# Full attention's first scores on four banks without fillers, own orders for both ends of the local stack, and later clears on GpSimd

## The chip, the cores and the metric

One program runs on all 8 cores of a Trainium2 chip, two cores for each of four batches; the cores exchange nothing. The metric is the device time of the slowest core in microseconds (us), from runs of the whole program.

## The reference

The input `x` has the shape 4 x 1024 x 128. Two blocks follow each other, each a normalisation and then two branches that are added to `x`.

```python
xn = _layernorm(x, axis=-1)
x = x + _L0_attn_ref(xn, ...) + _L0_ffn_ref(xn, ...)     # causal attention, 16 heads of 64; one 8-bit product
xn = _layernorm(x, axis=-1)
x = x + _L1_attn_ref(xn, ...) + _L1_ffn_ref(xn, ...)     # full attention, 16 heads of 8; the local stack
```

`_L1_ffn_ref` is the local stack: six layers over 1024 tokens, each with an attention in windows of 32 tokens (each window sees itself and the one before it, queries and keys are normalised, rotated and scaled) and a gated feed-forward of width 341. Both halves of a layer first shift half of the channels by one token.

## The kernel before, in words

A core computes all 1024 tokens of its batch up to the second normalisation, and from there the 640 rows (five tiles of 128) that it owns. The phases follow one another: load, first normalisation, causal attention (to 330 us on core 1), a turn that puts the core's own tiles first, second normalisation with the projections of full attention (`norm1_phase`, L603), full attention (`full_attention_phase`, L873), the local stack (`local_phase`, L1292), output.

**Second normalisation.** VectorE normalises two groups of four tiles (L698); TensorE transposes each group (L762) and multiplies it with the projection weights (L774, L775). The transposes of the second group stand on TensorE ahead of the first group's projections. GpSimd computes the two reciprocal roots and then clears the staging buffers of full attention (L742 to L748), three large memsets and four small ones.

**Full attention.** Heads are handled in eight pairs ("duos"). For each duo TensorE first computes 20 blocks of scores of 128 x 512 (pieces F0 to F19, L1007), whose row maxima VectorE takes (D0 to D19, L1091); a maximum over these (MR, L1095) goes through GpSimd into a staged operand (L965, L967), which TensorE transposes (R2, L1059) and ScalarE copies. Only then can the duo's second scores start (S, L1021), whose exponentials ScalarE takes (L1126) and which TensorE multiplies with the values (V, L1033). Each engine runs its own list of pieces with offsets (`FA_TENSOR` and its fellows); in the steady part the first scores of one duo lie beside the second scores of the duo before it. The first duo has nothing beside it. There TensorE issues fillers, matmuls of 256 columns whose result nobody reads (`keep_busy`, L42): four behind each F of duo 0, ten ahead of its R2 and eight ahead of its S0. An F goes to one of two PSUM banks (`FA_BANK`, r % 2), and waits until the reduction of the F two before it is done; banks 0 to 3 belong to the second scores.

**Local stack.** The stream has 30 steps (six layers by five tiles). A step is cut into pieces, and a piece has a place in a row of each engine's list with an offset: row c issues piece p of step c + offset. The lists `LO_TENSOR`, `LO_SCALAR`, `LO_VECTOR`, `LO_POOL` and `LO_SYNC` (L1196 on) hold one row for the whole stream, and pieces of steps that don't exist are left out at its ends. Of the pieces this text names X (transpose of the tile, L1530), K0, K1, Q0, Q1 (projections, L1537), V0, V1 (L1542), RA (rotation's sum on GpSimd, L1431), U (scaling of queries and keys on GpSimd, L1454), TQ, TK (their transposes, L1547), Z (probabilities by values, L1588), NZ (their normalisation, L1673), O (output projection, L1603), MID (first residual, L1681), SD (a DMA that shifts half of the channels), ST (statistics of the feed-forward's normalisation, L1684), E (last product, L1619) and OUT (second residual, L1703). `LO_BANK` gives each PSUM piece a bank, and `lo_before` derives from the order on TensorE whom a piece must wait for before it takes its bank.

Of the kernel before, what the change touches and what calls it, by code (L numbers as in the profile page):

```python
# [604 lines left out]
def norm1_phase(nc, keep):  # L605
# [4 lines left out]
    with ExitStack() as ctx:  # L610
# [55 lines left out]
        with nc.Block() as block:  # L666
# [60 lines left out]
            def _(pool):  # L727
# [13 lines left out]

                pool.memset(keep.stage[:], 0.0).then_inc(keep.stage_cleared, 1)  # L742
# [105 lines left out]

def fa_before():

    last, before = {}, {}
    for c in range(FA_FIRST, FA_LAST + 1):
        for piece, off in FA_TENSOR:
            use = fa_use(piece)
            if use and 0 <= c + off < FA_DUOS:
                before[use, c + off] = last.get(FA_BANK[use])
                last[FA_BANK[use]] = (use, c + off)
    return before
# [7 lines left out]
def full_attention_phase(nc, keep):  # L866
# [12 lines left out]
    with ExitStack() as ctx:  # L879
# [13 lines left out]
        S_BANK, G_BANK, Z_BANK = 0, 4, 7  # L893
# [22 lines left out]
        def shared(piece):  # L916

            return ps[:, G_BANK + FA_BANK[piece], :]
# [10 lines left out]
        with nc.Block() as block:  # L929
# [52 lines left out]
            def _(pe):  # L982
# [14 lines left out]
                def do(n, slot, piece):  # L997
                    s = slot % 2
                    if piece[0] == "F":
# [7 lines left out]
                        pe.matmul(shared(fa_use(piece)), rows1[s][o, t * P:(t + 1) * P], colT[slot][o, half * HALF_SEQ:(half + 1) * HALF_SEQ],  # L1007
                                  start=True, stop=True).then_inc(f_filled, 1)
                        if n == 0:
                            keep_busy(pe, keep, ps[:, S_BANK], 4)  # L1010
                    elif piece[0] == "S":
                        u = int(piece[1:])
                        j, half = u // 2, u % 2
                        if u == 0:
                            if n == 0:
                                keep_busy(pe, keep, ps[:, S_BANK], 8)
# [19 lines left out]
                    elif piece == "BK":  # L1036
                        pe.wait_ge(zT_copied, n + 1)
                        bank_free(n, piece)
                        for t in range(QT):
                            for half in range(2):  # L1040
                                lo, hi = max(t * P, half * HALF_Q), min((t + 1) * P, (half + 1) * HALF_Q)
                                if lo < hi:
                                    o = slice(2 * VC * half, 2 * VC * (half + 1))
                                    last = pe.matmul(shared(piece)[lo - t * P:hi - t * P, t * 2 * VC:(t + 1) * 2 * VC],
                                                     zT[:, lo - half * HALF_Q:hi - half * HALF_Q], keep.ident[:, o], start=True, stop=True)
                        last.then_inc(back_filled, 1)
                    else:
                        if piece == "R2":
                            if n == 0:
                                keep_busy(pe, keep, ps[:, S_BANK], 10)  # L1050
# [7 lines left out]
                        for t in range(TILES if side else QT):  # L1058
                            last = pe.transpose(shared(piece).bitcast(BF16)[:, t * P:(t + 1) * P],  # L1059
# [23 lines left out]
            def _(dve):  # L1083

                def do(n, slot, piece):
                    s = slot % 2
                    if piece[0] == "D":
# [3 lines left out]
                        dve.tensor_reduce(row_max[:, s, t, k, half:half + 1], shared(piece), AX.X, ALU.max).then_inc(reduced, 1)  # L1091
# [4 lines left out]
                    else:  # L1096
                        z = shared("BK")[:, 0:QT * 2 * VC].rearrange("p (a c) -> p a c", c=VC)
# [18 lines left out]
            def _(act):  # L1116

                def do(n, slot, piece):
# [13 lines left out]
                    else:  # L1132
# [3 lines left out]
                        act.copy(dst[:], shared(k).bitcast(BF16)[:, 0:SEQ if k == "C" else Q_ROWS]).then_inc(operand_copied[k], 1)  # L1136
# [8 lines left out]
def build(nc, dram, out):  # L1145
    with ExitStack() as ctx:
# [28 lines left out]
        with ExitStack() as c1:  # L1175
# [38 lines left out]
LO_POOL = [("RT", -4), ("RA1", 0), ("KP", -2), ("RA0", 0), ("CL", 0), ("TB", -1), ("NW", 0), ("YB", -4), ("RA3", 0),
           ("RA2", 0), ("U0", 0), ("U1", 0)]

LO_SYNC = [("VB", 0), ("W2", -1), ("SD", -2), ("W3", -1), ("W0", 0), ("W1", 0)]

LO_FIRST, LO_LAST = 0, STREAM - 1 + 5
# [653 lines left out]
```

## Time and profile before

| what | us |
|---|---|
| median of 3 runs (1120.65 to 1126.5) | 1121.35 |
| the profiled execution, its own time | 1119.31 |
| its span (slowest core, core 1) | 1117.5 |
| spans of all cores | 1094.9 to 1117.5 |
| TensorE busy on core 1 | 991.7 (89%) |
| VectorE busy | 860.2 (77%) |
| ScalarE busy | 671.7 (60%) |
| GpSimd busy | 414.6 (37%) |

The page shows the slowest core. A busy TensorE is not TensorE at its peak, since its matmuls are pipelined and their ends are modelled, and the engine runs at the granted share of its clock: 1.00 is 2.4 GHz, 0.50 is 1.2 GHz. The page's line of the granted clock by 40 slices shows where that falls: on core 1 it is lowest, 5 tenths, in the slice from 363 to 391 us.

### The profile page before, as it was taken

To read this page: it belongs to the slowest core of one execution; us is meant where nothing else is said; L and a number is where in the kernel's file an instruction comes from. 1 tells how busy PE (TensorE), PEld (TensorE's weight loads), DVE (VectorE), ACT (ScalarE), POOL (GpSimd) and SP (SyncE) were. 2 spreads that over 40 slices of the span, in tenths; PEclk is the share of its full clock that TensorE was granted. 3 is DMA by queue.
4 is the path that set the end of the run, shared out by engine and by line. 5 is a ranking of instruction groups with operands and counts; after the bars stand their busy time and mean duration, and the time that the engine had idled before them with its cause. 6 is when DMAs were issued, how large, how long until landed. Compare 5 with 4: busy or idle time off the path is not lost. (4 is left out here: it accounts for less than half of the span.)

```text
span 1117.5 us, 34102 instructions; the slowest of 8 cores (1094.9 to 1117.5 us)
## 1 busy us (share of the span) xinstructions
PE 991.7 (89%) x13485; PEld 652.5 (58%) x13485; DVE 860.2 (77%) x1669; ACT 671.7 (60%) x1328; POOL 414.6 (37%) x621
## 2 busy tenths in 40 slices
PE   1799999999966999998789998999999899899974
PEld 0465666666645333433356677667677667676764
DVE  4688888888846468882778798889888888888842
ACT  1465555655522057786546776768677777677653
POOL 2000000000005021213667577676657576666610
PEclk9999999999987589999889999999999999999995
DMA  4000000000000102200122232423333333332210
GB/s 104 1 1 1 1 1 2 1 1 1 1 1 16 58 29 70 70 25 1 48 68 68 54 100 76 119 75 102 87 94 86 92 92 89 86 96 72 56 43 13
DMA packets 47497, 55.89 MB, mean 50 GB/s; under 512 B 12654, under 2 KB 26732, under 8 KB 47340
## 3 DMA queue, kind: packets, MB, share of 16 engines
q1 hardware_dynamic: 47340, 53.71, 17.7%
q8 instruction: 109, 1.79, 0.6%
q14 instruction: 48, 0.39, 0.1%
HBM read 20.91 MB, written 0.33 MB: 19 GB/s over the span
## 5 line engine op out<-in xcount | busy, mean ns | idle before, releaser
L1431 POOL TENSOR_TENSOR lo_rot<-lo_by_cos,lo_by_sin 128x512 f32<-128x512 f32 x120 | 151.6, 1273 | 60.9 <-DVE lo_by_sin L1647 60.8
L1091 DVE TENSOR_REDUCE fa_row_max<-fa_ps 128x1 f32<-128x512 f32 x160 | 104.3, 687 | 34.8 <-PE fa_ps L1007 33.3
L1537 PE MATMUL lo_ps<-lo_wqk,lo_xT 128*128 128x512 f32 x240 | 118.1, 635 | 2.9 <-ACT lo_xT L1719 2.3
L563 ACT ACTIVATE ca_prob<-ca_ps,ca_neg_max 128x256 f32<-128x256 f32 (+7 forms) x128 | 93.8, 738 | 40.5 <-DVE ca_neg_max L509 39.8
L735 POOL TENSOR_SCALAR n_var<-n_meanvar 128x4 f32<-128x4 f32 x2 | 0.5, 226 | 312.2 <-DVE n_meanvar L688 312.2
L1454 POOL TENSOR_TENSOR lo_unit<-lo_rot,lo_rnorm 128x1024 f32<-128x1024 f32 x60 | 112.8, 1900 | 0.0
L1126 ACT ACTIVATE fa_prob<-fa_ps 128x640 f32<-128x640 f32 x128 | 83.9, 713 | 22.1 <-PE fa_ps L1021 18.4
L1645 DVE TENSOR_TENSOR lo_by_cos<-lo_ps,lo_tables 128x512 f32<-128x512 f32 x120 | 80.5, 671 | 21.1 <-ACT lo_square L1723 20.0
L469 PE MATMUL ca_ps<-ident,ca_prob 128*128 128x128 f32 x576 | 86.4, 286 | 7.1 <-DVE ca_prob L525 3.2
L469 PEld LDWEIGHTS ca_ps<-ident,ca_prob 128*128 128x128 f32 x576 | 65.3, 144 | 44.4 <-issue 18.9
L509 DVE TENSOR_REDUCE ca_neg_max<-ca_ps 128x2 f32<-128x256 f32 (+3 forms) x64 | 86.9, 1358 | 2.2
L1537 PEld LDWEIGHTS lo_ps<-lo_wqk,lo_xT 128*128 128x128 f32 x240 | 45.4, 201 | 71.9 <-issue 61.4
L459 PE MATMUL ca_ps<-ca_colT,ca_rowT 64*128 64x512 f32 (+3 forms) x384 | 78.8, 522 | 7.3 <-ACT ca_prob L563 7.1
L1723 ACT ACTIVATE lo_square<-lo_ps 128x512 f32<-128x512 f32 x120 | 68.7, 596 | 23.4 <-PE lo_ps L1537 22.0
L1651 DVE TENSOR_REDUCE lo_sumsq<-lo_square 128x8 f32<-128x512 f32 x120 | 75.7, 673 | 0.0
L516 DVE COPY ca_probT<-ca_ps 128x512 f32<-128x512 f32 x80 | 50.6, 632 | 24.5 <-PE ca_ps L469 24.0
L572 ACT COPY ca_probT<-ca_ps 128x512 f32<-128x512 f32 (+1 forms) x80 | 43.6, 545 | 42.7 <-PE ca_ps L469 42.7
L481 PE MATMUL ca_ps<-ca_probT,ca_val 128*64 128x256 f32 (+1 forms) x640 | 67.5, 361 | 1.4 <-DVE ca_probT L516 0.9
L1547 PEld LDWEIGHTS lo_ps<-ident,lo_unit 128*128 128x128 f32 x480 | 54.9, 141 | 21.3 <-issue 18.2
L1547 PE MATMUL lo_ps<-ident,lo_unit 128*128 128x128 f32 x480 | 62.4, 273 | 4.2 <-POOL lo_unit L1454 2.4
L1588 PE MATMUL lo_ps<-lo_vblocks,lo_probT 64*32 64x64 f32 x3840 | 48.1, 225 | 18.9 <-issue 18.9
L1542 PE MATMUL lo_ps<-lo_wv,lo_xT 128*128 128x512 f32 x120 | 63.1, 607 | 1.0 <-issue 1.0
(179 smaller groups left out, 2237.0 us busy)
## 6 DMA issues: line engine op xcount, KB each, us to landing
lo_vblocks<-lo_vrows SPq DMA_DIRECT2D x180, 128.0 KB, 2.4
lo_vblocks<-lo_vrows SPq DMA_DIRECT2D x120, 64.0 KB, 2.1
lo_wqk<-in_Wqk SPq DMA_DIRECT2D x48, 128.0 KB, 3.0
lo_wv<-in_Wv SPq DMA_DIRECT2D x24, 128.0 KB, 2.8
lo_wo<-in_Wo SPq DMA_DIRECT2D x24, 128.0 KB, 2.5
lo_w<-in_W SPq DMA_DIRECT2D x12, 170.5 KB
l_wqkv<-in_l_w SPq DMA_DIRECT2D x3, 512.0 KB, 10.9
ff_shifted<-y_mid SPq DMA_DIRECT2D x30, 31.8 KB
```

Source lines behind the costliest of these rows:

```text
L459: last = pe.matmul(sc[:, h, k:e], rowT[par][r, t * P:(t + 1) * P], colT[par][r, k:e], start=True, stop=True)
L469: last = pe.transpose(ps[:, T_BANK + g % 2, k * P:(k + 1) * P], prob[:, (TILES * n + t) % 3, h, j * P:(j + 1) * P], keep.ident[:])
L509: dve.tensor_reduce(neg_max[:, t, :], sc[:, :, 0:(t + 1) * P], AX.X, ALU.max, negate=True).then_inc(max_done, 1)
L563: last = act.activation(prob[:, (TILES * n + t) % 3, h, 0:(t + 1) * P], sc[:, h, 0:(t + 1) * P], ACT.Exp, bias=neg_max[:, t, h:h + 1], acc ...
L1091: dve.tensor_reduce(row_max[:, s, t, k, half:half + 1], shared(piece), AX.X, ALU.max).then_inc(reduced, 1)
L1126: act.activation(prob[:, j % 2, :, half * HALF_Q:(half + 1) * HALF_Q], ps[:, S_BANK + 2 * (u % 2):S_BANK + 2 * (u % 2) + 2, 0:HALF_Q], ACT ...
L1431: pool.tensor_tensor(rot[:, g].rearrange("p h d -> p (h d)"), by_cos[:, g], by_sin[:, g], ALU.add).then_inc(rot_done[g], 1)
L1454: pool.tensor_tensor(unit[:, a:b].rearrange("p c h d -> p (c h) d"), rot[:, a:b].rearrange("p c h d -> p (c h) d"), rnorm[:, s, 8 * a:8 * ...
L1537: pe.matmul(bank, tokens, wqk[ls][:, col:col + 512], start=True, stop=True).then_inc(qk_mm[c], 1)
L1547: last = pe.transpose(bank[:, j * P:(j + 1) * P], c[:, j * P:(j + 1) * P], keep.ident[:])
L1645: dve.tensor_tensor(oc, src, table(0, 0, LOC_HD), ALU.mult).then_inc(rot_parts[g], 1)
L1651: dve.tensor_reduce(sumsq[:, s, 8 * g:8 * g + 8], square[:, g].rearrange("p (h d) -> p h d", d=LOC_HD), AX.X, ALU.add).then_inc(sumsq_done ...
```

## The change

GpSimd waits for all eight normalised tiles before it clears. In full attention the three sorts of fillers of duo 0 go (the 16 ahead of everything stay), and F0 to F19 of duo 0 take banks 0 to 3 in turn, which the second scores use only after the last of these reductions; other duos keep two banks. In the local stack each engine gets three lists instead of one, for the first rows, the middle and the last rows, the banks are dealt anew, and `lo_sequence` walks the three lists and issues a piece only when its step is the next one of that piece.

```diff
                 for g in range(GROUPS_):
                     root(g)
 
+                pool.wait_ge(xn_done, TILES)
                 pool.memset(keep.stage[:], 0.0).then_inc(keep.stage_cleared, 1)
...
+def fa_bank(use, n):
+
+    if n == 0 and use[0] == "D":
+        return int(use[1:]) % 4
+    return 4 + FA_BANK[use]
...
-        S_BANK, G_BANK, Z_BANK = 0, 4, 7
+        S_BANK, Z_BANK = 0, 7
...
-                        pe.matmul(shared(fa_use(piece)), rows1[s][o, t * P:(t + 1) * P], colT[slot][o, half * HALF_SEQ:(half + 1) * HALF_SEQ],
+                        pe.matmul(shared(fa_use(piece), n), rows1[s][o, t * P:(t + 1) * P], colT[slot][o, half * HALF_SEQ:(half + 1) * HALF_SEQ],
                                   start=True, stop=True).then_inc(f_filled, 1)
-                        if n == 0:
-                            keep_busy(pe, keep, ps[:, S_BANK], 4)
...
-                            if n == 0:
-                                keep_busy(pe, keep, ps[:, S_BANK], 8)
                             pe.wait_ge(operand_copied["R2"], n + 1)
...
-                            if n == 0:
-                                keep_busy(pe, keep, ps[:, S_BANK], 10)
                             pe.wait_ge(parts_done, n + 1)
...
-LO_FIRST, LO_LAST = 0, STREAM - 1 + 5
...
+LO_FIRST, LO_HEAD, LO_TAIL, LO_LAST = -10, 6, 25, STREAM + 20
...
+def lo_sequence(orders):
+
+
+    done = {piece: 0 for piece, off in orders[1]}
+    for order, first, last in zip(orders, (LO_FIRST, LO_HEAD - 10, LO_TAIL - 10), (LO_HEAD, LO_TAIL, LO_LAST)):
+        for c in range(first, last):
+            for piece, off in order:
+                if c + off == done[piece] and c + off < STREAM:
+                    done[piece] += 1
+                    yield piece, c + off
...
-                stream(do, LO_TENSOR)
+                stream(do, (LO_TENSOR_HEAD, LO_TENSOR, LO_TENSOR_TAIL))
```

What this moves shows in the built order of instructions. First TensorE at the start of full attention; L1059 are the transposes R1 and C of duo 0, L1007 the pieces F, L47 the fillers. Before, each F is followed by four fillers:

```order
L1059 MATMUL fa_ps<-identb,fa_stage 128x128 x13
L1007 MATMUL fa_ps<-fa_colT,fa_rows_0 128x512
L47 MATMUL fa_ps<-identb 128x256 x4
L1007 MATMUL fa_ps<-fa_colT,fa_rows_0 128x512
L47 MATMUL fa_ps<-identb 128x256 x4
```

Now (L1062 are the transposes, L1016 the pieces F, L1026 the second scores) no filler stands between them:

```order
L1062 MATMUL fa_ps<-identb,fa_stage 128x128 x13
L1016 MATMUL fa_ps<-fa_colT,fa_rows_0 128x512 x14
L1062 MATMUL fa_ps<-identb,fa_stage 128x128 x5
L1016 MATMUL fa_ps<-fa_colT,fa_rows_0 128x512 x3
L1062 MATMUL fa_ps<-identb,fa_stage 128x128 x8
L1016 MATMUL fa_ps<-fa_colT,fa_rows_0 128x512 x3
L1016 MATMUL fa_ps<-fa_colT,fa_rows_1 128x512 x3
L1062 MATMUL fa_ps<-identb,fa_stage 128x128 x5
L1016 MATMUL fa_ps<-fa_colT,fa_rows_1 128x512 x3
L1026 MATMUL fa_ps<-fa_rows_0,fa_colT 128x320 x2
```

The 20 first scores of duo 0 (14 + 3 + 3) now follow each other but for the transposes of duo 1, and the second scores follow the R2 transposes (the last x5) with three F of duo 1 between.

Second, TensorE in the head of the local stack, around the tile transpose X of step 3 (`y_in`). Before, Z of step 0 (L1588) stands ahead of it:

```order
L1556 MATMUL lo_ps<-lo_mask,identb 128x512 x2
L1568 MATMUL lo_ps<-lo_kT,lo_qT 32x64 x64
L1588 MATMUL lo_ps<-lo_vblocks,lo_probT 32x64 x64
L1530 MATMUL lo_ps<-ident,y_in 128x128
L1542 MATMUL lo_ps<-lo_wv,lo_xT 128x512
L1537 MATMUL lo_ps<-lo_wqk,lo_xT 128x512 x4
```

Now (X is L1575, V is L1587, K and Q are L1582, Z is L1633):

```order
L1613 MATMUL lo_ps<-lo_kT,lo_qT 32x64 x64
L1620 MATMUL lo_ps<-ident,lo_prob 128x128 x4
L1575 MATMUL lo_ps<-ident,y_in 128x128
L1587 MATMUL lo_ps<-lo_wv,lo_xT 128x512
L1582 MATMUL lo_ps<-lo_wqk,lo_xT 128x512
L1633 MATMUL lo_ps<-lo_vblocks,lo_probT 32x64 x64
L1582 MATMUL lo_ps<-lo_wqk,lo_xT 128x512 x2
```

X, V0 and K0 of the new step have moved ahead of Z of step 0, and the last projection and the transposes of the steps before (L1592, L1620, L1640) are mixed.

Third, VectorE in a middle row, from the residual MID (`y_mid`) on. Before:

```order
L1681 TENSOR_TENSOR y_mid<-lo_ps,y_in 128x128
L1703 TENSOR_TENSOR y_in<-lo_ps,ff_yb 128x128
L1655 TENSOR_REDUCE lo_row_max<-lo_ps 128x16
L1658 TENSOR_TENSOR lo_diff<-lo_ps,lo_row_max 128x2x8x64
L1673 TENSOR_TENSOR lo_zrows<-lo_ps,lo_rden 128x8x64
L1684 BN_STATS ff_stats<-y_mid 128x6
L1685 BN_STATS ff_stats<-ff_shifted 128x6
L1687 BN_AGGR ff_meanvar<-ff_stats 128x2
L1673 TENSOR_TENSOR lo_zrows<-lo_ps,lo_rden 128x8x64
L1645 TENSOR_TENSOR lo_by_cos<-lo_ps,lo_tables 128x512
```

Now:

```order
L1726 TENSOR_TENSOR y_mid<-lo_ps,y_in 128x128
L1748 TENSOR_TENSOR y_in<-lo_ps,ff_yb 128x128
L1700 TENSOR_REDUCE lo_row_max<-lo_ps 128x16
L1703 TENSOR_TENSOR lo_diff<-lo_ps,lo_row_max 128x2x8x64
L1729 BN_STATS ff_stats<-y_mid 128x6
L1730 BN_STATS ff_stats<-ff_shifted 128x6
L1732 BN_AGGR ff_meanvar<-ff_stats 128x2
L1718 TENSOR_TENSOR lo_zrows<-lo_ps,lo_rden 128x8x64
L1690 TENSOR_TENSOR lo_by_cos<-lo_ps,lo_tables 128x512
L1691 TENSOR_TENSOR lo_by_sin<-lo_ps,lo_tables 128x8x32
L1692 TENSOR_TENSOR lo_by_sin<-lo_ps,lo_tables 128x8x32
L1718 TENSOR_TENSOR lo_zrows<-lo_ps,lo_rden 128x8x64
```

The statistics of the feed-forward (BN_STATS, which read the shifted channels that the SD DMA brings after MID) have moved ahead of the first NZ (`lo_zrows`), and the second NZ has moved behind the first rotation (`lo_by_cos`, `lo_by_sin`).

## Rows read from the trace of the kernel before

**Rows 1.** Spans and granted clock of two of the eight cores.

```profile
core 1: 1117.5 us, clock 0.953
...
core 7: 1097.8 us, clock 0.975
```

**Rows 2.** Stages of core 1: us; busy PE, PEld, DVE, ACT, POOL; clock; DMA.

```profile
366.40:404.10 37.70, 36.13 (x142) 15.18 (x142) 17.88 (x27) 2.40 (x3) 2.92 (x15) 0.55 0.05 15
404.10:524.50 120.40, 115.79 (x1101) 44.63 (x1099) 90.31 (x155) 96.89 (x155) 26.61 (x97) 1.00 0.16 45
...
531.50:626.00 94.50, 81.08 (x1462) 52.93 (x1463) 73.45 (x142) 55.38 (x110) 66.16 (x80) 0.93 0.22 59
626.00:1058.00 432.00, 410.39 (x7978) 301.78 (x7978) 374.25 (x764) 312.02 (x600) 284.81 (x374) 0.99 0.32 88
```

**Rows 3.** The same view of core 7: its first scores.

```profile
366.40:389.80 23.40, 22.14 (x144) 11.34 (x144) 17.73 (x27) 2.40 (x3) 2.96 (x15) 1.00 0.09 30
```

**Rows 4.** Timeline, core 1, second normalisation: start, duration, engine, line, [idle before].

```profile
337.03 1.11 DVE L698 TENSOR_SCALAR n_xn<-xq,n_meanvar,n_rstd 128x128 f32<-128x128 f32 x4 [0.30 <-POOL n_rstd L737]
...
338.26 3.51 POOL L742 MEMSET fa_stage<- 128x4096 bf16 x1
338.35 5.01 DVE L698 TENSOR_SCALAR n_xn<-xq,n_meanvar,n_rstd 128x128 f32<-128x128 f32 x4 [0.20 <-POOL n_rstd L737]
...
344.31 1.06 PE L774 MATMUL n_ps<-n_wqkv,n_xT 128*128 128x256 f32 x2
...
347.66 0.60 PE L774 MATMUL n_ps<-n_wqkv,n_xT 128*128 128x256 f32 x2
```

**Rows 5.** Timeline, core 1, first scores and what follows them.

```profile
366.36 0.37 PE L1007 MATMUL fa_ps<-fa_colT,fa_rows 64*128 64x512 bf16 x1 [1.19 <-ACT fa_colT L1136]
...
378.02 1.04 PE L47 MATMUL fa_ps<-identb 128*128 128x256 bf16 x4
...
396.08 0.69 DVE L1091 TENSOR_REDUCE fa_row_max<-fa_ps 128x1 f32<-128x512 f32 x1 [0.81 <-PE fa_ps L1007]
...
398.88 2.32 PE L47 MATMUL fa_ps<-identb 128*128 128x256 bf16 x10
...
403.18 1.05 PE L47 MATMUL fa_ps<-identb 128*128 128x256 bf16 x8
...
404.16 0.31 PE L1021 MATMUL fa_ps<-fa_rows,fa_colT 64*128 64x320 bf16 x2
...
404.72 3.08 DVE L1091 TENSOR_REDUCE fa_row_max<-fa_ps 128x1 f32<-128x512 f32 x5 [0.72 <-PE fa_ps L1007]
```

**Rows 6.** Groups by line, core 1, from 366.4 to 404.1 us.

```profile
L47 PE MATMUL fa_ps<-identb 128*128 128x256 bf16 x98 | 23.6, 397 | 0.0
L1091 DVE TENSOR_REDUCE fa_row_max<-fa_ps 128x1 f32<-128x512 f32 x26 | 17.7, 691 | 22.7 <-PE fa_ps L1007 22.6
```

**Rows 7.** Timeline, core 1, head of the local stack.

```profile
543.86 2.50 POOL L1431 TENSOR_TENSOR lo_rot<-lo_by_cos,lo_by_sin 128x512 f32<-128x512 f32 x2
...
554.98 3.67 PE L1537 MATMUL lo_ps<-lo_wqk,lo_xT 128*128 128x512 f32 x8
...
570.52 0.37 PE L1588 MATMUL lo_ps<-lo_vblocks,lo_probT 64*32 64x64 f32 x2 [1.97 <-issue]
...
570.83 0.47 PE L1530 MATMUL lo_ps<-ident,y_in 128*128 128x128 f32 x1
...
572.80 5.10 PE L1537 MATMUL lo_ps<-lo_wqk,lo_xT 128*128 128x512 f32 x8
```

**Rows 8.** Waits of VectorE, core 1, 626 to 1040 us: total us, times, longest.

```profile
DVE y_mid L1681 <- PE lo_ps L1603: 11.5, 18, 0.9
DVE y_in L1703 <- PE lo_ps L1619: 10.4, 22, 0.9
...
DVE ff_stats L1684 <- DMA ff_shifted<-y_mid: 5.7, 14, 0.6
DVE lo_zrows L1673 <- PE lo_ps L1588: 4.7, 8, 0.9
```

More of the change, by code:

```diff
@@ L855, in fa_before @@
             if use and 0 <= c + off < FA_DUOS:
-                before[use, c + off] = last.get(FA_BANK[use])
-                last[FA_BANK[use]] = (use, c + off)
+                bank = fa_bank(use, c + off)
+                before[use, c + off] = last.get(bank)
+                last[bank] = (use, c + off)
     return before
@@ new lines @@
+LO_SCALAR_TAIL = [("CTK1", -1), ("SQ3", 0), ("FC", -4), ("CZ1", -3), ("CZ0", -3), ("RN", 0), ("G", -4), ("CT1", -2),
+                  ("CV0", 0), ("XC", 1), ("CV1", 0), ("EX", -1), ("SQ1", 1), ("SQ0", 1), ("CTK0", 0), ("CTQ0", 0),
+                  ("CT0", -1), ("SQ2", 1), ("CTQ1", 0)]
+LO_VECTOR_HEAD = [("MID", -40), ("ROT2", -29), ("SUM3", -36), ("NO", -40), ("ST", -24), ("ROT1", -19), ("PR", -28),
+                  ("OUT", -37), ("NZ1", -19), ("ROT3", -21), ("ROT0", -13), ("SM", -10), ("SUM0", -41), ("DN", -60),
+                  ("NZ0", -27), ("SUM1", -36), ("SUM2", -22)]
@@ new lines @@
+LO_VECTOR = [("MID", -4), ("OUT", -5), ("SM", -2), ("ST", -4), ("NZ0", -3), ("ROT1", 0), ("NZ1", -3), ("SUM0", 0),
+             ("ROT0", 0), ("NO", -4), ("SUM2", 0), ("SUM1", 0), ("SUM3", 0), ("ROT2", 0), ("ROT3", 0), ("DN", -2),
+             ("PR", -4)]
+LO_VECTOR_TAIL = [("ST", -6), ("NZ1", -5), ("NZ0", -5), ("ROT1", -2), ("ROT0", -2), ("NO", -6), ("SUM0", -2), ("SUM2", -2),
+                  ("SUM1", -2), ("SUM3", -2), ("ROT3", -2), ("ROT2", -2), ("PR", -6), ("MID", -5), ("DN", -4), ("OUT", -6),
+                  ("SM", -3)]
@@ L1225, in lo_before @@
+def lo_sequence(orders):
[6 more added lines that the diff above has]
+                    yield piece, c + off
 def lo_before():
     last, before = {}, {}
-    for c in range(LO_FIRST, LO_LAST + 1):
-        for piece, off in LO_TENSOR:
-            if piece in LO_BANK and 0 <= c + off < STREAM:
-                before[piece, c + off] = last.get(LO_BANK[piece])
-                last[LO_BANK[piece]] = (piece, c + off)
+    for piece, n in lo_sequence((LO_TENSOR_HEAD, LO_TENSOR, LO_TENSOR_TAIL)):
+        if piece in LO_BANK:
+            before[piece, n] = last.get(LO_BANK[piece])
+            last[LO_BANK[piece]] = (piece, n)
@@ L1372, in stream @@
         def stream(do, order):
-            for c in range(LO_FIRST, LO_LAST + 1):
-                for piece, off in order:
-                    n = c + off
-                    if 0 <= n < STREAM:
-                        do(n // QT, n % QT, n, piece, int(piece[-1]) if piece[-1].isdigit() else 0)
+            for piece, n in lo_sequence(order):
+                do(n // QT, n % QT, n, piece, int(piece[-1]) if piece[-1].isdigit() else 0)
         with nc.Block() as block:
@@ L1481, in do @@
                         lo.make_table(pool, l + 1, t)
-                stream(do, LO_POOL)
+                stream(do, (LO_POOL_HEAD, LO_POOL, LO_POOL_TAIL))
             @block.tensor
@@ L1705, in _ @@
                 dve.wait_ge(constants, 16 * CONSTANTS)
-                stream(do, LO_VECTOR)
+                stream(do, (LO_VECTOR_HEAD, LO_VECTOR, LO_VECTOR_TAIL))
             @block.scalar
```

57 lines of the change are left out of this document (35 added, 22 removed).

## The prediction, before the result was known

> **What bounds the kernel now.** I read the spans of the cores first, then busy time by stage of the slowest core and of an undisturbed one, then the timelines of the stages that the change touches, and last what VectorE waits for in the steady local stack. The kernel's time is that of its slowest core, and this is core 1, 19.7 us behind core 7 at a lower mean clock [rows 1]. The stage tables show where most of that arises: from the first F of duo 0 to the first S, core 1 takes 37.7 us at a granted clock of 0.55, core 7 takes 23.4 us at 1.00 [rows 2, 3]. So 14.3 of the 19.7 us are lost in one short stage whose pace hangs on the clock. The reader should see why: TensorE is busy there for 36.13 of 37.70 us, but 23.6 us of that are 98 fillers, while VectorE, which has 26 reductions to do, is busy for 17.88 us and idle for 22.6, waiting for F [rows 2, 6]. At half clock four fillers take 1.04 us [rows 5] and stand in front of the next F on the same engine: the fillers set the pace. After this stage full attention runs with TensorE busy 115.79 of 120.40 us, and the steady local stack with TensorE at 410.39 and VectorE at 374.25 of 432.00 us [rows 2]: two engines close to full, so an order there can only trade small waits.
>
> **The clears (normalisation 2).** The first four normalised tiles take 1.11 us; the next four take 5.01 us, and they begin 0.09 us after GpSimd's clear of 3.51 us has begun [rows 4]. The change makes the clear wait for these tiles, so I take 5.01 - 1.11 = 3.9 us off. It lies on the path: the transposes of these tiles stand ahead of the first projections on TensorE. What is late next are GpSimd's own clears, which now begin where the tiles end; but they run beside the projections, and GpSimd is not needed until the first rotation is done. Bounds: if the projections, begun sooner, all run at the low level, a pair of 256 columns takes 1.06 instead of 0.60 us [rows 4] in up to six more pairs (and half as much again for their 128-column parts), which eats nearly all of it: 0 to -4.5 us. I take -3.9, since the rows differ in nothing but the clear.
>
> **The first scores.** Without fillers and with four banks, F runs ahead of VectorE, and the reductions follow at VectorE's pace: five in 3.08 us, so (3.08 - 0.69)/4 = 0.60 us each [rows 5]. An F takes 0.37 us at full clock; at half clock four fillers, 1,024 columns, took 1.04 us [rows 5], so the 512 columns of an F take about 0.52 us, still under 0.60. VectorE thus sets the pace at either level. The last of 20 reductions starts 0.4 + 19 x 0.60 = 11.8 us after the first F. From there to the first S it took 404.16 - 396.08 = 8.1 us, with ten fillers (2.32 us) and eight (1.05) in it [rows 5]; both go, 4.7 stay. Sum 16.5 us instead of 37.8 (366.36 to 404.16): -21.3 on core 1, -6.9 on core 7. Bounds: at best the 4.7 shrinks by another 1 us (-22.3); at worst the stage is no shorter than core 7's 23.4 (-14.4).
>
> **The clock behind it.** Nothing keeps TensorE busy now while VectorE sets the pace, so I expect every core to enter the second scores at 1.2 GHz, where core 1 entered them at 1.00 [rows 2]. Such an entry has a price in the trace: four projections of the local stack took 5.10 us where they take 3.67 at full clock [rows 7], +1.4 us, and TensorE returned by itself. I take +2 for the denser stage here; bounds 0 and +7 (five such entries).
>
> The Trainium skill, page "TensorE: Matmul & The Clock Gate", section "A second HAM failure mode: psum-queue depth-cycling", speaks against removing fillers: it tells of a kernel whose matmuls went round the PSUM banks and left the engine idle for moments often enough that the clock swung between its two levels, at a loss. By that rule the 20 first scores would run low on every core; the sum would still be the one above, since VectorE sets their pace. The trace agrees only in part: the clock swung here with the fillers in place, 0.55 on core 1 against 1.00 on core 7 [rows 2, 3].
>
> **Head of the local stack.** Steps 0 to 5 are a chain of latencies in a fixed row. Before X of step 3 stands Z of step 0, whose last two matmuls came after 1.97 us without any; X started at 570.83, and the projections behind it ran at the low level, 5.10 us against 3.67 [rows 7]. Now X, V0 and K0 of step 3 go ahead of Z. I credit 1.4 us for the projections at full clock, half as much, 0.7, for V (two matmuls of the same size beside their four), and 2.3 for X itself (the gap of 1.97 us and the 0.31 from its end to X; the rest of Z, which X no longer waits for either, I leave out). Before U of step 0 stand two sums on GpSimd, 2.50 us [rows 7]; now one of them comes sooner, 1.25 us earlier for U. That is 5.65; I take -7, with a small part of the same at X of steps 4 and 5, where the order changes alike. Bounds: -12 (all of it at one more X), +2 (a new wait of the size of Z's gap).
>
> **Middle and tail.** The rows are nearly the same pipeline. Against: the statistics now come before the first NZ, which takes 0.7 us off the cover of the SD transfer, and VectorE already waited 14 times there, 5.7 us in some 23 rows [rows 8]: up to +0.6 us a row. For: the waits for Z at NZ, 4.7 us (0.2 a row), go, and a VectorE that arrives later at MID and OUT finds O and E done: these waits are 11.5 + 10.4 us, 0.95 a row [rows 8]. The two cancel roughly; I take 0, bounds +0.6 and -0.95 on about 25 rows, +15 and -24. In the tail MID waits for the feed-forward of the step before in both orders: 0.
>
> **The sum**, on the profiled execution (1119.3 us of its own, span 1117.5): 1119.3 - 3.9 - 21.3 + 2 - 7 + 0 = **1089 us**. By the same steps core 7 ends at 1097.8 - 3.9 - 6.9 + 2 - 7 = 1082.0 in span against core 1's 1087.3, so core 1 still sets the time. The median of the runs shown is 2.0 us above this execution; I don't add that, since the spread between executions comes largely from the stage that no longer depends on the clock.
>
> **The rivals.**
> - *The middle rows get longer.* The SD wait of 0.6 us a row is not absorbed. For: 14 waits there already. Against: 0.95 us a row of slack at MID and OUT. Time 1089 + 15 = 1104.
> - *The middle rows get shorter.* VectorE's MID and OUT waits go altogether: 1089 - 24 = 1065. Against: O and E stand behind the same products in the new order.
> - *The clock stays low: slower.* Place: full attention after the first scores. For: on core 1 the clock came back only at the ten fillers ahead of R2 and S0, which go. Against: the projections of normalisation 2 fell from 1.06 to 0.60 us a pair with no filler before them [rows 4], so a stream of matmuls alone brings it back, and full attention is such a stream. Price: eight duos in 120.40 us are 15 us each, with TensorE busy 14.5 of it [rows 2]; at half clock each costs up to 14.5 us more. The other terms gain 32.2, so it decides from 2.2 duos at the low level; with all eight, 1087 + 116 = 1203.
> - *The change does less than it says.* The four banks give nothing and the first scores keep core 7's 23.4 us: 1089 + 6.9 = 1096.
>
> **How the numbers follow.** The forecast (1077 to 1101, the middle within 0.5 us a row) has 0.58; longer rows 0.15; shorter rows 0.17; banks that give nothing 0.05; the clock that stays low 0.05. The range 1069 to 1106 takes in the forecast, the longer rows, the fewer gains in banks, and most of the shorter rows; outside it lie the low clock and the end of the shorter rows. A measurement of this kernel can tell about 0.5% from no change, so faster means under 1115.7 us: all cases but the low clock, less 0.01 for several bounds at their bad ends at once, 0.94. Of the low clock's 0.05 and this 0.01, 0.02 land within 0.5%, 0.04 slower.
>
> **What would show it.** Right: the second four tiles in about 1.1 us; from the first F to the first S about 16.5 us on all cores, with VectorE's waits for F gone from 22.6 us to a few; the spans of the cores closer together; X of step 3 ahead of Z of step 0, and X of step 6 some 7 us earlier after X of step 0; SD waits at ST up, MID and OUT waits down. Wrong: a granted clock well under 1.00 between the first S and the last V; a middle row over 0.5 us off; a core that is late for another reason than its first scores.

## The result and the profile after

The changed kernel takes **1093.47 us** (median of four runs, 1088.85 to 1114.39) against 1121.0 us for the kernel before in the same comparison: ratio 0.975, 95% interval 0.970 to 0.980. The forecast was 1089 us in a range of 1069 to 1106. The profiled execution took 1091.54 us. In some executions a few cores run part of the way at a lower granted clock (0.81 in a stretch of e1); such totals (here 1114.39) are left out of the ratios, but two of the four behind e1's ratio are of this kind, and the means below leave out four cores of e1 from its local stack on. Below I read stages, as means over the cores of a profiled execution, rather than totals.

The spans of the cores, which were 1094.9 to 1117.5 us, now lie within 8 us [rows 1]:

```profile
core 1: 1088.8 us, clock 0.961
core 2: 1082.4 us, clock 0.966
core 3: 1089.8 us, clock 0.960
```

The second normalisation, timeline of core 1 [rows 4]. The second group of four tiles takes as long as the first, and GpSimd's clear follows it:

```profile
339.27 1.11 DVE L698 TENSOR_SCALAR n_xn<-xq,n_meanvar,n_rstd 128x128 f32<-128x128 f32 x4 [0.20 <-POOL n_rstd L737]
...
340.45 3.51 POOL L743 MEMSET fa_stage<- 128x4096 bf16 x1 [1.21 <-DVE n_xn L698]
341.14 0.55 PEld L775 LDWEIGHTS n_ps<-n_wqkv,n_xT 128*128 128x128 f32 x2
341.35 1.06 PE L775 MATMUL n_ps<-n_wqkv,n_xT 128*128 128x256 f32 x2
```

The stages of core 1 [rows 2] (us; busy TensorE, weight loads, VectorE, ScalarE, GpSimd; clock; DMA): first F to first S, then to the end of full attention, X of step 0 to X of step 6, and 432 us of the steady local stack.

```profile
363.68:379.58 15.90, 12.71 (x45) 3.65 (x45) 14.86 (x26) 2.40 (x3) 1.88 (x10) 0.55 0.23 79
379.58:502.00 122.42, 118.19 (x1100) 44.82 (x1100) 91.68 (x157) 97.23 (x155) 27.66 (x102) 0.97 0.15 44
508.90:598.60 89.70, 79.13 (x1335) 51.74 (x1335) 70.23 (x140) 55.03 (x109) 63.58 (x80) 0.93 0.23 62
598.60:1030.60 432.00, 405.31 (x8105) 298.07 (x8104) 358.74 (x766) 315.84 (x599) 289.83 (x374) 1.00 0.33 88
```

The first scores took 37.7 us on core 1 and take 15.9 at the same low clock. The timeline of core 1 [rows 5, 6] shows why: twenty reductions without a break, 0.60 us each, and TensorE waiting for VectorE where VectorE had waited for TensorE.

```profile
364.08 12.05 DVE L1094 TENSOR_REDUCE fa_row_max<-fa_ps 128x1 f32<-128x512 f32 x20 [3.43 <-PE fa_ps L1016]
...
365.43 5.38 PE L1016 MATMUL fa_ps<-fa_colT,fa_rows 64*128 64x512 bf16 x9 [0.21 <-DVE fa_row_max L1094]
```

The head of the local stack on core 1, timeline of TensorE [rows 7]: L1613 are the products of queries and keys of step 1, L1575 is X of step 3, L1587 its V0.

```profile
542.36 1.20 PE L1613 MATMUL lo_ps<-lo_kT,lo_qT 64*32 64x64 f32 x101
545.92 0.53 PE L1613 MATMUL lo_ps<-lo_kT,lo_qT 64*32 64x64 f32 x27 [2.36 <-issue]
546.38 1.11 PE L1620 MATMUL lo_ps<-ident,lo_prob 128*128 128x128 f32 x4
547.29 0.42 PE L1575 MATMUL lo_ps<-ident,y_in 128*128 128x128 f32 x1
547.50 1.91 PE L1587 MATMUL lo_ps<-lo_wv,lo_xT 128*128 128x512 f32 x2
```

X of step 3 comes 38.35 us after X of step 0, where it came after 39.30. A pause of 2.36 us that nothing in the profile explains ("issue") stands ahead of it again, and V0 still runs at the low level, 1.91 us.

The waits of VectorE on core 1 in 414 us of the steady rows [rows 8] (total us, times, longest):

```profile
DVE ff_stats L1729 <- DMA ff_shifted<-y_mid: 24.5, 20, 1.7
DVE y_mid L1726 <- PE lo_ps L1648: 14.3, 19, 0.8
DVE lo_sumsq L1696 <- ACT lo_square L1768: 11.9, 20, 1.9
DVE y_in L1748 <- PE lo_ps L1664: 7.6, 20, 0.4
...
DVE lo_zrows L1718 <- PE lo_ps L1633: 0.2, 1, 0.2
```

The wait for the shifted channels at ST grew from 5.7 to 24.5 us, 0.8 us a row. What became shorter shows in the groups by line. First the kernel before, core 1, 626 to 1040 us, then the change, 598 to 1012 us (busy us, mean ns): the first half of the feed-forward's normalisation.

```profile
L1692 DVE TENSOR_SCALAR ff_xn<-y_mid,ff_meanvar,ff_rstd 128x64 f32<-128x64 f32 x23 | 26.0, 1132 | 0.0
```

```profile
L1737 DVE TENSOR_SCALAR ff_xn<-y_mid,ff_meanvar,ff_rstd 128x64 f32<-128x64 f32 x23 | 8.0, 350 | 3.3 <-POOL ff_rstd L1514 3.3
```

And a wait on TensorE that was 0.3 us before, and is in no forecast of mine: projections that take the bank of a Z must wait for the NZ behind ST (waits of TensorE, same stretch).

```profile
PE lo_ps L1582 <- DVE lo_zrows L1718: 15.2, 16, 1.5
```

### The profile page after: what moved, and what is told of

The parts are those of the page before. It is cut to its first block and busy times, and to the rows that moved or that the text cites. A ratio compares the mean times of both kernels' runs of the same rounds, so it can differ in the third digit from the quotient of the medians.

```text
span 1089.8 us, 33908 instructions; the slowest of 8 cores (1082.4 to 1089.8 us)
## 1 busy us (share of the span) xinstructions
PE 966.3 (89%) x13387; PEld 637.0 (58%) x13387; DVE 835.5 (77%) x1669; ACT 676.1 (62%) x1328; POOL 416.5 (38%) x621
## 5 line engine op out<-in xcount | busy, mean ns | idle before, releaser
L1582 PE MATMUL lo_ps<-lo_wqk,lo_xT 128*128 128x512 f32 x240 | 129.0, 648 | 18.1 <-DVE lo_zrows L1718 14.7
L1094 DVE TENSOR_REDUCE fa_row_max<-fa_ps 128x1 f32<-128x512 f32 x160 | 102.7, 685 | 16.7 <-PE fa_ps L1016 15.0
L1768 ACT ACTIVATE lo_square<-lo_ps 128x512 f32<-128x512 f32 x120 | 72.3, 603 | 41.0 <-PE lo_ps L1582 40.8
L1696 DVE TENSOR_REDUCE lo_sumsq<-lo_square 128x8 f32<-128x512 f32 x120 | 77.9, 677 | 18.6 <-ACT lo_square L1768 18.5
L1592 PEld LDWEIGHTS lo_ps<-ident,lo_unit 128*128 128x128 f32 x480 | 57.3, 144 | 34.2 <-issue 33.5
L1582 PEld LDWEIGHTS lo_ps<-lo_wqk,lo_xT 128*128 128x128 f32 x240 | 41.4, 200 | 58.7 <-DVE lo_zrows L1718 28.5
L1592 PE MATMUL lo_ps<-ident,lo_unit 128*128 128x128 f32 x480 | 65.0, 277 | 4.5 <-POOL lo_unit L1499 3.6
L1016 PE MATMUL fa_ps<-fa_colT,fa_rows 64*128 64x512 bf16 x160 | 56.7, 421 | 6.9 <-DVE fa_row_max L1094 4.9
L525 DVE TENSOR_SCALAR ca_prob<-ca_prob,ca_rden 128x256 f32<-128x256 f32 (+7 forms) x128 | 60.8, 517 | 2.3
## 6 DMA issues: line engine op xcount, KB each, us to landing
l_wqkv<-in_l_w SPq DMA_DIRECT2D x3, 512.0 KB, 10.7
```

What stands on the lines that cost most here:

```text
L1582: pe.matmul(bank, tokens, wqk[ls][:, col:col + 512], start=True, stop=True).then_inc(qk_mm[c], 1)
L1592: last = pe.transpose(bank[:, j * P:(j + 1) * P], c[:, j * P:(j + 1) * P], keep.ident[:])
L1696: dve.tensor_reduce(sumsq[:, s, 8 * g:8 * g + 8], square[:, g].rearrange("p (h d) -> p h d", d=LOC_HD), AX.X, ALU.add).then_inc(sumsq_done ...
```

## The experiments

Means over eight cores of each profiled execution, in us, from the starts of these instructions: second four tiles to first F; first F to first S (its range where cores differ); first S to last V; X of step 0 to X of step 6; X of step 0 to MID of step 5; MID of step 5 to MID of step 25; X of step 0 to the end. The last column is the ratio to the kernel before on the same chip, with its interval.

| run | tiles to F | F to S | S to V | X0 to X6 | X0 to MID5 | MID5 to MID25 | X0 to end | ratio |
|---|---|---|---|---|---|---|---|---|
| before | 28.2 | 28.5 (23.4 to 37.8) | 119.8 | 93.3 | 144.0 | 361.3 | 583.3 | 1 |
| the change | 24.5 | 15.9 | 122.2 | 89.3 | 141.7 | 361.5 | 580.3 | 0.975 (0.970 to 0.980) |
| e1 | 28.1 | 18.95 | 121.9 | 93.0 | 145.3 | 360.1 (cores 2 to 5) | | 0.987 (0.976 to 0.998) |
| e2 | 28.2 | 30.8 (23.4 to 37.8) | 119.8 | 88.2 | 142.0 | 361.2 | 578.9 | 0.988 (0.978 to 0.998) |
| e3 | 28.1 | 15.9 | 121.8 | 88.5 | 141.0 | 360.1 | 577.7 | 0.974 (0.960 to 0.988) |
| e4 | 24.6 | 15.9 | 121.9 | 89.5 | 138.9 | 351.5 | 567.0 | 0.960 (0.951 to 0.970) |
| e5 | 24.6 | 23.4 | 119.8 | 88.5 | 142.0 | 362.4 | 579.4 | 0.976 (0.968 to 0.984) |
| e6 | 24.7 | 24.7 | 122.3 | 86.2 | 139.8 | 362.4 | 578.7 | 0.978 (0.969 to 0.987) |
| e7 | 24.4 | 15.9 | 122.3 | 95.6 | 148.9 | 364.1 | 590.4 | 0.980 (0.971 to 0.988) |
| e8 | 24.6 | 15.9 | 122.0 | 89.6 | 140.7 | 356.0 | 573.4 | 0.967 (0.960 to 0.974) |
| e10 | 24.5 | 15.9 | 122.1 | 90.2 | 139.8 | 348.4 | 564.8 | 0.958 (0.950 to 0.965) |
| e11 | 28.2 | 32.4 (23.4 to 37.8) | 119.8 | 93.9 | 144.7 | 362.1 | 585.3 | 0.997 (0.994 to 1.001) |
| e12 | 24.6 | 15.9 | 122.1 | 89.4 | 139.4 | 345.9 | 562.2 | 0.954 (0.947 to 0.961) |
| e13 | 24.5 | 15.9 | 122.1 | 90.6 | 141.2 | 347.1 | 565.2 | 0.960 (0.959 to 0.961) |

**e1: the fillers out, two banks kept.**

```diff
--- before
-                        if n == 0:
-                            keep_busy(pe, keep, ps[:, S_BANK], 4)
...
-                                keep_busy(pe, keep, ps[:, S_BANK], 8)
...
-                                keep_busy(pe, keep, ps[:, S_BANK], 10)
```

> The kernel before, with the three sorts of fillers of duo 0 taken out and nothing else; first scores keep two banks. Theory (fillers set the pace of that stage, banks only add the rest): with two banks an F waits for the reduction two before it, so a pair takes 0.60 us of reduction, about 0.2 of hand-over, an F of 0.39 to 0.60 and 0.2 of hand-over, 1.4 to 1.6 us for two or 0.70 to 0.80 each instead of 0.60; first F to first S 18 to 20 us on all cores alike instead of 23.4 to 37.8, and the slowest core about 1099. Rival 1 (the banks make most of it): the stage stays at 22 us or more. Rival 2 (two banks are enough): 15.9 us as in the change, slowest core about 1096.

Measured 18.95 us on every core. The row of core 1's first scores:

```profile
365.28:384.23 18.95, 14.69 (x45) 3.99 (x45) 15.81 (x26) 2.40 (x3) 1.88 (x10) 0.55 0.12 35
```

So of core 1's 21.9 us the fillers made 18.9 and the banks, once the fillers were gone, 3.05 (the clears have no part in it: e3, with four banks and the early clears, takes 15.9 too); the spread of the cores in this stage ended with the fillers. The theory held in size; "the banks make most of it" and "two banks are enough" both fell. The fastest of its four runs took 1102.45 us, against about 1099 thought.

**e5: fillers kept, on four banks.**

```diff
+                        if n == 0:
+                            keep_busy(pe, keep, ps[:, Z_BANK], 4)
...
+                                keep_busy(pe, keep, ps[:, Z_BANK], 8)
...
+                                keep_busy(pe, keep, ps[:, Z_BANK], 10)
```

> The change with all three sorts of fillers of duo 0 back (4 behind each F, 10 ahead of R2, 8 ahead of S0), written to bank 7 so that the four banks stay. Together with the kernel before, the change and the run without fillers on two banks this fills a table of fillers by banks. Theory (the fillers alone hang the stage on the clock): 20 times an F and four fillers, 0.6 to 0.7 us at full clock and 1.5 at half, and the fillers ahead of R2 and S0: 20 to 23.4 us on cores at 1.00, 35 to 38 us on cores near 0.55, so cores apart by some 15 us again; first S to last V 119.8 us on all. Rival (four banks free the stage from the clock whatever stands between): under 20 us on all cores.

The pace at full clock came as the theory had it, but its cores apart by 15 us did not, nor the rival's 20 us. All eight cores took 23.38 us, at full clock:

```profile
361.47:384.85 23.38, 21.82 (x142) 11.23 (x143) 17.73 (x27) 2.40 (x3) 2.95 (x15) 1.00 0.13 33
```

The fillers do set the pace (23.4 against 15.9), but the clock held on all cores, and the second scores then took 119.8 us. F to S and S to V together: 143.2 here, 138.1 in the change. Keeping the clock was worth 2.4 us and cost 7.5. Why it held here, and not on five cores of the kernel before (24.9 to 37.8 us), is open: this kernel differs from it in the banks and in the later clears, which no run takes apart with the fillers in place. In the kernel before the clock fell on core 1 at the second group of fillers, before any F could have waited for a bank.

**e6: a few fillers.** One behind each F, six ahead of R2, six ahead of S0, in bank 7.

> The change with a few fillers in bank 7: one behind each F of duo 0, six ahead of R2, six ahead of S0. The second scores of the change begin at the low level of the clock and take 122 us to the last V instead of 119.8. Theory (one filler is too little to hold the clock, and at the low level it makes an F with filler longer than a reduction): an F of 0.39 to 0.60 and a filler of 0.26 against 0.60, stage 17.5 to 20 us instead of 15.9, first S to last V 120 to 122, so no gain or a loss of 1 to 3 us. Rival (it holds the clock): stage 16 to 17 us at 1.00, first S to last V 119.8, 1 to 2 us gained.

Direction right, size worse than thought: 24.7 us instead of 17.5 to 20, and the second scores began low all the same.

```profile
362.11:386.75 24.64, 23.07 (x78) 7.85 (x78) 17.60 (x27) 2.40 (x3) 3.38 (x16) 0.54 0.21 53
```

The timeline of TensorE on core 1 has three pairs at full clock without a pause between them, and then the fall in the middle of the fourth (shown from the third pair on):

```profile
363.17 0.39 PE L1016 MATMUL fa_ps<-fa_colT,fa_rows 64*128 64x512 bf16 x1
363.49 0.28 PE L47 MATMUL fa_ps<-identb 128*128 128x256 bf16 x1
363.70 0.39 PE L1016 MATMUL fa_ps<-fa_colT,fa_rows 64*128 64x512 bf16 x1
364.02 0.36 PE L47 MATMUL fa_ps<-identb 128*128 128x256 bf16 x1
364.31 0.60 PE L1016 MATMUL fa_ps<-fa_colT,fa_rows 64*128 64x512 bf16 x1
364.85 0.40 PE L47 MATMUL fa_ps<-identb 128*128 128x256 bf16 x1
```

From there a pair takes 0.86 us, as an F with four fillers takes at full clock. So a little filling buys nothing and costs 8.8 us. It does not show that one filler was too thin to hold the clock: wherever it fell in the first scores, in the profiled execution of any version, with or without fillers, it fell 1.2 to 2.0 us behind the first F, ahead of which TensorE had stood still for 1.19 us. That the cause lies ahead of the F's would fit this; but e5 had the same 1.19 us and kept the clock.

**e3: the clears early again** (the change without `pool.wait_ge(xn_done, TILES)`).

> The change without the one wait ahead of GpSimd's clears. Theory: the second four normalised tiles take about 5.0 us again beside the clear, and the way from them to the first staged copy of full attention is 3.6 to 3.9 us longer on every core; time 1094 to 1096 against 1091.5. Rival (something else shortened that stretch, such as the clock): the stretch stays at 26.3 to 26.8 us.

28.1 us from tiles to F against 24.5: 3.6, as thought. Its total is not to be told from the change's, which shows how small a gain of 3.6 us is beside the spread of the local stack.

**e2: only the local lists** (the kernel before with the new lists and banks).

> The kernel before with the new lists and banks of the local stack alone (fillers, two banks and early clears as before). Theory (the lists give a few us in the head and nothing after it): X of step 0 to X of step 6 shorter by 3.5 to 4.5 us on each core, X of step 0 to MID of step 5 by about 2, MID of step 5 to MID of step 25 within 1.5 us; from X of step 0 to the end about 3 us less in the mean of the cores; time about 1117. Rival (the lists carry a large part of the gain): 6 us or more from X of step 0 to the end in the mean of the cores, time 1112 or less.

From X of step 0 to the end 4.4 us less in the mean: 2.0 up to MID of step 5, 2.3 in the tail, 0.1 between. The theory had the middle and MID of step 5 right. It was short at X of step 6 (5.1 us earlier, not 3.5 to 4.5), gave the tail too little, and was 1.4 us short in its sum; the rival's 6 us were not reached. The time, 1111.1 to 1116.2 us, came under the theory's 1117; it still hangs on how many cores lose the clock in the first scores, so the stages decide.

**e7: no own order at the head.**

```diff
-                stream(do, (LO_TENSOR_HEAD, LO_TENSOR, LO_TENSOR_TAIL))
+                stream(do, (LO_TENSOR, LO_TENSOR, LO_TENSOR_TAIL))
```

and the same on the other four engines.

> The change with the middle lists in place of the five head lists, so that the first rows have no order of their own. Theory (the head lists give the few us of the head): X of step 0 to X of step 6 and X of step 0 to MID of step 5 longer by 2 to 5 us than the change's 89.3 and 141.7, the middle as it was (361.5), time 1093 to 1098. Rival (the lists of the middle make the head as short, the own lists add nothing): within 1 us of the change in both, time unchanged.

X0 to X6 longer by 6.3 us, X0 to MID5 by 7.1, more than the theory's 2 to 5; the middle, thought unchanged, 2.6 longer. So the head lists are worth 7 us against the new middle lists, but those alone would have made the head 4.9 us worse than before (148.9 against 144.0). What is left against the kernel before is the difference, 2.3.

**e4: the first NZ ahead of ST.**

```diff
--- the change
-LO_VECTOR = [("MID", -4), ("OUT", -5), ("SM", -2), ("ST", -4), ("NZ0", -3), ("ROT1", 0), ("NZ1", -3), ("SUM0", 0),
+LO_VECTOR = [("MID", -4), ("OUT", -5), ("SM", -2), ("NZ0", -3), ("ST", -4), ("ROT1", 0), ("NZ1", -3), ("SUM0", 0),
```

> The change with one pair of VectorE's middle list exchanged: the first NZ ahead of ST, as the kernel before has it. In the profile of the change VectorE waits 18 us in 18 middle rows for the shifted channels at ST, where it waited 4 to 5, and TensorE's projections wait 9 to 12 us for an NZ behind that. Theory (the wait at ST is on the path, for the NZ and the projections behind it): NZ takes 0.69 us of the cover back, so 0.5 to 0.7 us a row on some 24 rows, 12 to 17 us in all, time about 1077; the projections' wait for NZ falls to under 4 us. Rival 1 (the wait only covers another): the rows keep 18.0 us and the waits go to MID, OUT or the squares; time 1090 to 1093. Rival 2 (the two half-width normalisations of the feed-forward come to lie beside GpSimd's scaling again, 0.36 to 1.13 us each row): the gain is eaten, 1090 to 1095.

The 20 middle rows fell from 361.5 to 351.5 us, and X0 to the end by 13.3. Waits on core 4 from 670 to 1000 us, first of the change, then of this run:

```profile
DVE ff_stats L1729 <- DMA ff_shifted<-y_mid: 18.7, 16, 1.7
...
PE lo_ps L1582 <- DVE lo_zrows L1718: 9.7, 13, 1.4
```

```profile
DVE ff_stats L1729 <- DMA ff_shifted<-y_mid: 8.0, 11, 1.2
...
PE lo_ps L1582 <- DVE lo_zrows L1718: 0.4, 1, 0.4
```

On this core ST lost 10.7 us of waits, TensorE's wait for NZ 9.3, and the 20 rows 8.1 (10.0 in the mean). So the order of ST and NZ was on the path; that it acted through the projections that wait for NZ fits e8 below, where ST hardly waits and the rows are longer all the same, TensorE waiting 3.2 us for NZ. Not all of ST's wait was won: NZ now waits for Z, 9.9 us in 6 times instead of 1.0, the five long ones right behind pauses in Z that the last section tells of. X0 to the end lies within the theory's 12 to 17 us; the time, 1079.9 to 1083.2, stays above its 1077.

**e8: ST behind the first rotation too** (`NZ0, ROT1, ST, NZ1`).

> The run with the first NZ ahead of ST, and ST moved behind the first rotation too. That run has 8 us of waits for the shifted channels left in 18 middle rows, and 361.5 us from MID of step 5 to MID of step 25 became 351.5. Theory (the waits at ST are still on the path): the rotation's 1.48 us cover them, 0.3 to 0.5 us a row, 342 to 346 us for the 20 rows, time 1073 to 1077. Rival (the normalisation behind ST comes later by as much and the products of the feed-forward with it): MID and OUT wait longer, 351 to 354 us, time 1080 to 1084.

The theory fell. ST waits 1.0 us now, but the rows are 4.5 us longer than in e4. Waits on core 4:

```profile
POOL ff_var L1512 <- DVE ff_meanvar L1732: 30.4, 16, 4.5
...
DVE lo_by_cos L1690 <- ACT lo_square L1768: 16.7, 18, 1.9
```

GpSimd stands 30.4 us for the statistics instead of 7.2, and the rotation, called earlier, waits for its squares, 16.7 us instead of 3.5. The waits did not go to MID and OUT, as the rival had it (12.2 + 6.1 us after 11.3 + 5.7). Which of the two made the rows longer is not shown.

**e11: is the stretched normalisation on the path in the kernel before?**

```diff
--- before
-             ("SUM0", 0), ("NO", -4), ("SUM2", 0), ("SUM3", 0), ("SUM1", 0), ("ROT3", 0), ("DN", -2), ("ROT2", 0),
+             ("SUM0", 0), ("SUM2", 0), ("SUM3", 0), ("NO", -4), ("SUM1", 0), ("ROT3", 0), ("DN", -2), ("ROT2", 0),
```

> The kernel before with one piece moved in VectorE's list of the local stack: the feed-forward's normalisation (NO) behind the sum SUM3 instead of behind SUM0. In the kernel before its first half began beside a rotation's sum on GpSimd in all rows and took 1.14 us in the mean; in the change it mostly lies beside nothing and takes 0.36. Theory (sharing with GpSimd stretches it, and VectorE's time is on the path): 0.30 to 0.40 us instead of 1.14, and MID of step 5 to MID of step 25 falls from 361.3 to 346 to 355 us. Rival 1 (another wait takes the place, as in the change, where the same 15 us were lost at ST): 0.30 to 0.40 us for the piece, 359 to 362 us for the rows. Rival 2 (its length has another cause): 1.1 us still.

Rival 1, to 0.1 us. Core 4, 660 to 1000 us, and its wait from 670 to 1000 us (6.3 us before):

```profile
L1690 DVE TENSOR_SCALAR ff_xn<-y_mid,ff_meanvar,ff_rstd 128x64 f32<-128x64 f32 x19 | 5.8, 304 | 0.0
```

```profile
DVE ff_prodT L1696 <- ACT ff_gelu L1767: 18.7, 14, 2.3
```

The piece fell from 1139 to 304 ns, the rows did not move (362.1), and VectorE waits 12.4 us more for the feed-forward, which now starts later.

**e10, e12, e13: what else the gap can take.** e10 puts both NZ ahead of ST (`NZ0, NZ1, ST, ROT1`); e12 is e4 with O ahead of S1 on TensorE (`HA, O, S1, E`); e13 is both.

> The run with the first NZ ahead of ST, and the second NZ ahead of ST too, so that the rotation stays behind ST. There 8.0 us of waits were left at ST in 18 middle rows; moving ST behind the rotation instead made GpSimd's scalar work behind ST late. Theory (a piece that is ready belongs in the gap, as long as ST comes no later): the second NZ's 0.69 us cover most of the wait, 0.2 to 0.4 us a row, 344 to 348 us from MID of step 5 to MID of step 25, time 1073 to 1079. Rival (TensorE is the bound of these rows by now, busy 326.6 of 340 us): 350 to 353 us, time 1080 to 1084. Rival 2 (the second NZ is not ready there and waits for Z): 354 us or more.

> The run with the first NZ ahead of ST, and on TensorE the output projection O ahead of the second half of the scores S1, which stands between HA and O. VectorE waits 12.1 us for O at MID in 19 rows of that run, 0.75 us each. Theory (MID is on the path, through the shifted channels and through OUT to the next X): MID some 0.7 us earlier in a row, OUT's wait of 6.1 us shorter, 345 to 349 us from MID of step 5 to MID of step 25. Rival (the second half of the scores comes later by 2 us and the row maximum waits for it, or TensorE is the bound): 351 to 355 us.

> The two best orders together: both NZ ahead of ST on VectorE and O ahead of S1 on TensorE, the rest as in the change. Alone they gave 348.4 and, with one NZ ahead, 345.9 us from MID of step 5 to MID of step 25; TensorE was busy 330 of 340 us in the latter. Theory (ST had only 0.4 us of waits left there, so the second NZ covers nothing more and TensorE is near its bound): 344 to 347 us, time 1072 to 1076. Rival (the two add): 342 us or less, time under 1071. Rival 2 (the rotation behind ST comes later for nothing): 348 us or more.

e10 gave 348.4, e12 345.9, e13 347.1 us for the 20 rows, each within 0.4 us of its theory's span or in it: both orders help, and the two don't add. In e12 the wait at MID is gone and stands at OUT; in e13 one at the squares grew. Core 4, 670 to 1000 us, e12, then e13:

```profile
DVE y_in L1746 <- PE lo_ps L1662: 18.3, 15, 1.3
DVE lo_sumsq L1694 <- ACT lo_square L1766: 7.3, 16, 1.9
```

```profile
DVE lo_sumsq L1694 <- ACT lo_square L1766: 14.8, 19, 1.9
```

e13 ran 1076.97 to 1079.06 us in five runs, 1.5% under the change (0.960 against 0.975, the intervals apart). That is above the 1072 to 1076 thought. e12, without the second NZ ahead of ST, is as good or better: 1073.23 us in its profiled execution, 1074.66 in another.

## Why the prediction was right, and where it was not

**The clears.** Forecast -3.9, measured -3.7 in the mean (28.2 to 24.5), and e3 gives 3.6 back. The bound's six more pairs at the low level did not come: on core 1 the first three pairs of 256 columns take 1.06, 1.06 and 1.01 us, where they took 1.06, 1.06 and 0.73.

**The first scores.** Forecast 16.5 us on all cores, measured 15.90 on all. The mechanism was right: VectorE sets the pace, 20 reductions of 0.60 us. The clock had fallen on all cores here, so that the pace is the same at full clock was not tried. e1 splits the gain: fillers 18.9 on core 1, banks 3.05. The rival that the banks give nothing fell, and its price was off too: without four banks the stage takes 18.95 us (e1), not the 23.4 that the rival took over from the kernel with fillers.

**The clock behind it.** Forecast +2, measured 2.0 on core 1 and 2.4 in the mean. The first scores run at 0.55 and the second begin there. The Trainium skill's rule that I weighed (page "TensorE: Matmul & The Clock Gate", section "A second HAM failure mode: psum-queue depth-cycling") would have the first scores low on every core, and they are; it would not have changed the sum, and did not. But in e6 the clock fell with no pause of TensorE between the first F and the fall. The rival of a clock that stays low through full attention fell: on core 1 it is 1.00 from 8 us after the first S, with no filler to bring it back (stages of core 1, columns as in [rows 2]):

```profile
379.58:387.50 7.92, 7.92 (x48) 2.15 (x48) 6.38 (x10) 4.21 (x7) 1.50 (x7) 0.61 0.06 17
387.50:395.50 8.00, 7.83 (x81) 2.84 (x80) 6.97 (x12) 7.58 (x13) 2.54 (x13) 1.00 0.20 68
```

The price goes with the time at the low level: on six cores the clock is back 6.1 to 6.5 us after the first S and the stretch takes 121.8 to 122.0 us, on cores 4 and 6 after 9.5 us, and it takes 123.1.

**The head: the step that failed.** Forecast -7 from X of step 0 to X of step 6; measured -4.6 on core 1 and -4.0 in the mean. I took the 1.97 us ahead of X of step 3 as the price of Z standing there, and gave X 2.3 and its V 0.7 us for it. The pause does not belong to Z: the new order has one of 2.36 us in the products of step 1, ahead of the same X, which came 0.95 us sooner, and V still ran low, 1.91 us. Nor did the 1.25 us credited to U of step 0 come. Only one sum stands right before it now, but U begins 15.08 us behind X of step 0 (508.94), where it began 14.79 behind it (531.53). Timeline of GpSimd on core 1, before and after:

```profile
546.32 1.90 POOL L1454 TENSOR_TENSOR lo_unit<-lo_rot,lo_rnorm 128x1024 f32<-128x1024 f32 x1
```

```profile
524.02 3.76 POOL L1499 TENSOR_TENSOR lo_unit<-lo_rot,lo_rnorm 128x1024 f32<-128x1024 f32 x2
```

In the mean of the cores 1.1 us were won by X of step 3, 2.9 by X of step 5, 4.0 by X of step 6; what won the rest behind step 3 is open. I had also overlooked that part of what the head gives is taken again before MID of step 5 (-2.3 by then), and e7 shows why the head was no pure gain: its own lists first have to make good 4.9 us that the new middle order costs there.

**The middle: the right number by the wrong route.** Forecast 0, measured +0.2 on 20 rows. The step "the two cancel" named the waits at ST (up to 0.6 us a row) against those at MID and OUT. ST did grow, by more, 0.8 us a row; but MID and OUT did not pay: on core 1 they went from 11.5 + 10.4 to 14.3 + 7.6, the same sum. What went down most is VectorE's own work: its two halves of the normalisation took 26.0 + 7.0 us and take 8.0 + 9.1, 15.9 less, as all but 3 of the 46 no longer begin beside an instruction of GpSimd that holds them. I had priced exactly this effect in the clears and did not look for it in the rows. Other waits of VectorE moved too, most of all the one at the squares, which is new (11.9 us). That this saving is what covered ST is argued, not shown: in the kernel before it gives nothing alone (e11), and the pauses told of below became fewer too: TensorE's idle time that nothing explains fell on core 1 from 17.4 to 7.6 us in the same stretch. Shown is that the order of ST and NZ was on the path (e4). The first rival, longer rows by the SD wait, was right that ST's wait would grow, past its 0.6 us a row, and wrong in its sum. The tail, 0 in the forecast, gave about 1 us, and 2.3 in e2.

**The whole.** The terms gave 1087.3 us for core 1's span; it was 1088.8: -3.6, -21.9, +2.0, -6.2 in the local stack and 0.9 later at the start. That the local stack came near the forecast's -7 on this core is in part luck: 2.9 of its 6.2 us fell in the middle rows, where 0 was forecast and the mean of the cores has +0.2; in the mean the local stack gave 3.0. Core 1 no longer sets the time; core 3 does, by a local stack of 586 us where others take 576 to 583.

## What to carry to other kernels

Fillers that keep a clock up must not stand in the chain that sets the pace: here they cost 7.5 us where the clock that they kept was worth 2.4, and 18.9 where they lost it. Where an instruction waits for a transfer, put work that is ready in front of it (10 us here), but only as much as delays nobody in order behind its result (e8). A forecast of zero should be checked by its parts: two large errors, 0.8 and 0.7 us a row, stood behind this one.

## What the runs showed of the hardware

- **Pauses at fixed places of TensorE's instructions.** In the runs of 128 small matmuls TensorE pauses for 1 to 2.5 us with no releaser. Number TensorE's matmuls, weight loads and sequencer records in the trace, and take all pauses over 1 us inside these runs: there are 107 on the eight cores of the kernel before (18.8 us a core), 48 in the change (12.1). All 155 lie at a number that leaves 187 or 188 when divided by 256, whatever piece stands there, and the same holds in e4, e7, e8, e10, e12 and e13. An edit ahead of such a run shifts which piece is hit; that fits the pause that left Z and came back in the products. The Trainium skill, page "Advanced Engine Details and Errata", section "ISA Cache", tells of instruction cache lines of 16 KB, which are 256 instructions. The distance agrees; that a late line is the cause was not tried.
- **A VectorE normalisation is held until a GpSimd instruction that began before it ends**: 1132 ns in the mean for 128x64 instead of 304, and all 240 of them on the eight cores of the kernel before end 0.05 to 0.06 us behind the rotation's sum; four tiles take 5.01 us instead of 1.11 beside the clears. Yet freeing it was worth 3.6 us in one place and nothing in the other.
- **The clock fell within a stretch without pauses** (e6, 1.5 to 2.0 us behind the first F) and held through another with the same idle time ahead of its first F (e5, 1.19 us).
